# VectorE's low halves and results one slot later, and projection chunks as early as their ring allows

### What is the reference?

```python
# x: (8, 32, 32, 256); 7 x 7 windows of 8 x 8 pixels, stride 4; 8 heads of 32
def _L0_conv_ref(x, w_qkv, w_out, b_out, rel_h, rel_w):
    ...
    qkv = jnp.einsum('bnwlc,oc->bnwlo', xv, w_qkv)
    q, kk, v = jnp.split(qkv, 3, axis=-1)
    ...
    dots = jnp.einsum('bnwlhd,bnwmhd->bnwhlm', q, kk) * scale
    ...
    attn = jax.nn.softmax(dots, axis=-1)
    out = jnp.einsum('bnwhlm,bnwmhd->bnwlhd', attn, v).reshape(B, nH, nW, L, C)
    out = jnp.einsum('bnwlc,oc->bnwlo', out, w_out) + b_out
    ...
    res = jnp.zeros_like(x).at[:, Ai, Aj, :].add(out)
    return res
...
    x = x + _L0_conv_ref(_gn(x), L0_conv_w_qkv, L0_conv_w_out, L0_conv_b_out, L0_conv_rel_h, L0_conv_rel_w)
    x = x + _L1_conv_ref(_gn(x), L1_conv_global_feat, ...)
```

### Which lines change?

The four chunks of a band go, keys first, into the slots that begin with the last step of the band before the last (two, one, one); before, one chunk went into each slot and the rest into the last slot ahead of the band. ScalarE and VectorE take all of them in the slot of the projection, also for band 1. On VectorE the low half of the attention output of t-3 and the copy of a finished result move from the end of slot t to slot t+1, behind its maxima and subtraction and ahead of its inverse. For bands 2 to 6 the chunks stood in slots 3 to 6, 7 to 9, 10 to 13, 14 to 16 and 17 to 20; they stand now in 3 to 5, 6 to 8, 10 to 12, 13 to 15 and 17 to 19. Results are in slots 7, 10, 14, 17, 21 and 24, as before.

```diff
 def projected():
 
-    slots = {0: [(1, 0), (1, 1)], 1: [(1, 2)], 2: [(1, 3)]}
-    for band in range(2, BANDS):
-        chunks = [(band, n) for n in range(NS)]
-        for t in range(last_step(band - 2) + band % 2, first_step(band)):
-            slots[t] = [chunks.pop(0)]
-        slots[first_step(band) - 1] += chunks
+    slots = {}
+    for band in range(1, BANDS):
+        first = last_step(band - 2) if band > 1 else 0
+        slots |= {first: [(band, n) for n in CHUNKS[0:2]], first + 1: [(band, CHUNKS[2])], first + 2: [(band, CHUNKS[3])]}
     return slots
 
+CHUNKS = [2, 3, 0, 1]
 PROJECTED = projected()
-
-COPIED = PROJECTED | {0: [(1, 0)], 1: [(1, 1)], 2: [(1, 2), (1, 3)]}
...
             def project(b, n, use):
 
-                if n == 0:
+                if n == CHUNKS[0]:
                     pe.wait_ge(u_staged[b % U_RING], (b // U_RING + 1) * 16)
...
-                        pe.wait_ge(S["pj_copied"], USES[band, NS - 1] + 1 if band else NS)
+                        pe.wait_ge(S["pj_copied"], USES[band, CHUNKS[-1]] + 1 if band else NS)
...
             def projection_low(b, n, use):
 
-                dve.wait_ge(S["pj_hi"], b * NS + n + 1)
+                dve.wait_ge(S["pj_hi"], b * NS + CHUNKS.index(n) + 1)
...
+                if t >= NS:
+                    out_low(t - NS)
+                if t - 1 in RESULT_SLOT:
+                    copy_result(RESULT_SLOT[t - 1], USES[RESULT_SLOT[t - 1]])
                 if t >= 1:
                     invert(t - 1)
-                for band, n in COPIED.get(t, []):
+                for band, n in PROJECTED.get(t, []):
                     projection_low(band, n, USES[band, n])
-                if t >= 3:
+                if t == ALL_STEPS - 1:
+                    invert(t)
                     out_low(t - 3)
                 if t == ALL_STEPS - 1:
-                    invert(t)
-                if t in RESULT_SLOT:
                     copy_result(RESULT_SLOT[t], USES[RESULT_SLOT[t]])
                 rows_of_step(t)
...
-                for band, n in COPIED.get(t, []):
+                for band, n in PROJECTED.get(t, []):
                     copy_projection(band, n, USES[band, n])
```

### What does the profiler show before the change?

How to read it: one execution, slowest core, us unless ns; L and a number is a source line. 1 busy time by engine, 2 the same in 40 slices (tenths; PEclk the granted TensorE clock), 3 DMA queues, 4 the chain that set the end, 5 groups by cost and what they waited for, 6 DMA issues and landing times.

```text
span 358.1 us, 7338 instructions; the slowest of 8 cores (353.5 to 358.1 us)
## 1 busy us (share of the span) xinstructions
PE 320.4 (89%) x2604; PEld 184.9 (52%) x2604; DVE 268.2 (75%) x628; ACT 262.7 (73%) x777; POOL 243.2 (68%) x266
## 2 busy tenths in 40 slices
PE   4998988997999779899999998999899989997874
PEld 4884665655656556887332344434444435443433
DVE  2688777787788553365999869798889888988774
ACT  1247776876776655216946399999999999999992
POOL 6342876556553543867999606778787878787985
PEclk9999999999999898989999999999999999999999
DMA  6351040431303011103000000000000010000000
GB/s 144 122 108 43 4 46 3 86 56 32 58 0 59 1 31 31 32 0 90 0 0 23 2 0 24 2 22 16 24 15 22 16 24 16 22 17 23 15 4 29
DMA packets 9433, 11.26 MB, mean 31 GB/s; under 512 B 1578, under 2 KB 7604, under 8 KB 9396
## 3 DMA queue, kind: packets, MB, share of 16 engines
q1 hardware_dynamic: 8304, 10.17, 13.5%
q10 hardware_dynamic: 1092, 0.61, 0.7%
HBM read 3.69 MB, written 1.06 MB: 13 GB/s over the span
## 4 chain that ended last, share of the span: by engine, by line
PE 42%; ACT 31%; DVE 20%; DMA 3%; issue 3%
ACT junk L1360 11%; ACT z_ring L1372 8%; PE ps L799 6%; PE ps L678 4%; PE ps L486 4%; ACT big L1256 4%; DVE z_ring L1173 3%; PE ps L488 3%; PE ps L487 3%; DVE big L994 3%; DVE mx L993 2%; PE ps L795 2%; PE ps L493 2%; PE ps L854 2%; ACT big L1245 2%
## 5 line engine op out<-in xcount | busy, mean ns | idle before, releaser
L1520 POOL TENSOR_TENSOR acc<-z_ring,acc 128x512 f32<-128x512 f32 x69 | 87.9, 1273 | 23.0 <-ACT z_ring L1372 16.7
L1173 DVE SCALAR_TENSOR_TENSOR z_ring<-ps,ssq,rows_bc 128x256 f32<-128x256 f32 x208 | 86.3, 478 | 1.8
L1360 ACT ACTIVATE junk<-ps 128x256 f16<-128x256 f32 x208 | 80.7, 460 | 1.1 <-PE ps L857 0.8
L1372 ACT ACTIVATE z_ring<-z_ring 128x1024 f32<-128x1024 f32 x51 | 58.5, 1152 | 0.0
L1360 ACT ACTIVATION_READ_ACCUMULATOR junk<-ps 128x1 f32 x208 | 56.9, 286 | 0.0
L1453 POOL TENSOR_TENSOR big<-big,rz 128x512 f32<-128x512 f32 (+1 forms) x25 | 25.6, 1025 | 42.5 <-DVE rz L1008 42.4
L854 PE MATMUL ps<-big,ot 128*128 128x512 f16 x104 | 39.5, 380 | 7.1 <-DVE z_ring L1173 7.1
L855 PE MATMUL ps<-big,ot 128*128 128x512 f16 x104 | 39.4, 379 | 0.0
L1002 DVE TENSOR_TENSOR big<-ps,big 128x256 f16<-128x256 f32 (+1 forms) x25 | 10.4, 419 | 28.1 <-ACT big L1262 28.1
L1256 ACT ACTIVATE big<-ps 64x512 f32<-64x512 f32 x49 | 28.7, 585 | 3.2 <-PE ps L648 2.9
L1510 POOL TENSOR_TENSOR z_ring<-w_taps,feat 128x512 f32<-128x512 f32 x20 | 27.0, 1374 | 5.8 <-ACT feat L1299 5.8
(11 more groups left out here) (207 smaller groups left out, 814.5 us busy)
## 6 DMA issues: line engine op xcount, KB each, us to landing
z_ring<-z_ring SPq DMA_DIRECT2D x6, 256.0 KB, 4.2
ot_mix<-ot SPq DMA_DIRECT2D x16, 96.0 KB, 2.2
out<-out_sb SPq DMA_DIRECT2D x8, 128.0 KB, 2.1
feat<-in_w_qkv SPq DMA_DIRECT2D x1, 768.0 KB, 8.6
res_even<-z_ring SPq DMA_DIRECT2D x3, 256.0 KB, 4.0
w_taps<-taps_apart SPq DMA_DIRECT2D x12, 64.0 KB, 3.4
res_odd<-z_ring SPq DMA_DIRECT2D x3, 256.0 KB, 4.2
x_pix<-in_x ACTq DMA_DIRECT2D x4, 128.0 KB, 4.8
```

The costliest lines, as they stand in the source:

```text
L1173: last = V.scalar_tensor_tensor(z_ring[:, slot, u, at], ps[:, pair_bank(2 * p + u), at], ssq[:, slot, 2, n:n + 1], rows_bc[:, 0, :], ALU.m ...
L1360: last = A(junk[:, g % 4 * 2 + o, :], ps[:, pair_bank(g), o * C:(o + 1) * C], ACT.Square, accum_out=ssq[:, g // 2 % ZR, 0, n:n + 1])
L1372: A(z, z, ACT.Prelu, alpha=NEG_SLOPE).then_inc(S["l_ready"], 1)
L1520: G.tensor_tensor(acc[:, u, :], *terms, ALU.add).then_inc(S["l_added"], 1)
```

### How long did it take before?

| what | us |
| --- | --- |
| median of 3 runs (lowest, highest) | 358.33 (357.33, 378.44) |
| the profiled execution: its time, its span on the slowest core | 359.85, 358.1 |
| spans of the eight cores | 353.5 to 358.1 |
| busy over the span: TensorE, VectorE, ScalarE, GpSimd | 320.4, 268.2, 262.7, 243.2 |
| first and last start of the row maxima (L993), slots 0 and 24 | 28.1, 135.1 |
| VectorE idle ahead of the low half of the attention output (L1002), waiting for ScalarE's copy (L1262) | 28.1 |
| GpSimd idle ahead of the scaling (L1453), waiting for VectorE's inverse (L1008) | 42.4 |
| granted TensorE clock, 120 to 135 us | 0.87 |

### What did the forecast say?

With the ring gone, TensorE bounds slots with chunks: 87.5 us against about 100. Of 12.5 us, thin slots keep 3.5, VectorE lists 1 to 2; key chunks may add 1. About 8.5 us saved: 350 us, range 345 to 355.

### Faster or slower?

The edit saved 1.4% of the run time.

Six runs each gave 354.16 us after the change and 359.81 us before (medians); the ratio is 0.9857, 95% interval 0.9818 to 0.9897. One of the six runs of each kernel was in a slower state of the chip (385.16 and 378.44 us), and the ratio leaves it out. The time lies in the predicted range, near its upper end; the outcome that was given the highest chance, faster by over 2%, did not come.

A forecast was written before the change was run, and what follows sets the result against it.

The forecast's parts named there:

- faster by over 2%: Whole kernel: the outcome given the highest chance, 0.66, beside 0.29 for within 2% and 0.05 for slower.
- a ring through VectorE and ScalarE: Attention loop: low half waits for ScalarE's last copy, next maxima wait behind it; equal slots 3.94 us apart.
- the waits at a band's start: Band starts: scores no longer wait for the last query chunk, 1.5 us at 87.4 us; counted within the sum.
- The first slots: Start of the loop: the quicker key chunks in slot 0 may add 1 us of gain.
- TensorE's clock in the thin slots late in the loop: Strongest way to slower: longer TensorE pauses in thin slots lower its clock, 0.87 in 120 to 135 us, further; 361 us.
- 87.5 us of TensorE's own work: Slots 3 to 24: 22 x 2.28, 20 x 1.15 for chunks, 6 x 2.38 for output projections give 87.5 us.
- 3.5 us that the five slots without chunk or output projection keep: Five thin slots: chain of exponent, GpSimd half sums, VectorE inverse, GpSimd scaling estimated at 3.0 us; 3.5 us stay.
- VectorE's longer lists: Where query chunks meet row work and results, longer VectorE lists keep 1 to 2 us of the saving.
- about 100 us: Slots 3 to 24 before the change: put at about 100 us, against 87.5 us of TensorE work after.
- the 8.5 us forecast: Whole kernel: about 8.5 us saved, as not all of the loop's 12.5 us will come.
- The phases behind the loop: After the attention loop: these phases only shift.

### Why the time fell by 5 us and not by 8.5

**The main cause of the gain is VectorE's new order, and it is larger than the gain.** With that order alone, and every chunk left where it was, the kernel took 349.93 us beside 358.66 us before (ratio 0.9745, interval 0.9715 to 0.9775); the change as a whole took 354.16 us (ratio 0.9857, interval 0.9818 to 0.9897). By the ratios the order saves 9.1 us and the rest of the change takes 4.0 us back.

**That a ring through VectorE and ScalarE set the pace was right.** In 22 slots VectorE idled up to 1.8 us for ScalarE's last copy before it did the low half of the attention output, and only then took the next maxima. With the low half behind the maxima of the next slot, that idle time fell from 24.1 to 3.4 us between 26 and 140 us. With this order alone, slots 5, 12 and 19, with one chunk each, went from 3.93, 3.95 and 3.83 us to 3.36 us, which is TensorE's own work. More came from the slots ahead of a band's start, 5.1 of the 7.8 us that the loop lost. The new slots with the old order kept the ring (22.7 us idle) and took 362.15 us, 3.5 us more than before.

**That the earlier chunks take away the waits at a band's start was the step that failed.** The prediction counted the waits of the scores there, such as 1.5 us at 87.4 us, as something that goes with the change as a whole, and read that one as a wait for a query chunk. It was a wait for a key chunk, the last in the old order, and it was mostly a product of the ring: with VectorE's order alone these waits fell from 6.8 to 1.9 us, 1.25 us of them at slot 21, with every chunk where it was. After that, TensorE is busy in 43.84 of 44 us in the middle of the loop (39.29 before), and a chunk that moves forward only moves work. It leaves slots 9, 16 and 20 without a chunk, and there TensorE waits for probabilities or for VectorE: 2.74, 2.74 and 4.15 us, where scores, values, turning and sums alone are 2.2 us. With queries first and all else as changed, the kernel took 352.00 us against 349.93 us with the order alone, 2.2 us by the ratios; 0.6 us of these belong to slots 0 to 2, whose chunks are the same in both.

**The first slots were expected to gain up to 1 us, and they lost 0.7 us.** Slots 0 to 2 grew from 11.35 to 12.07 us. With queries first they took 11.97 us, and with the same chunks in these slots, but some of band 1's copied one slot later as before, 11.36 us. So the earlier copies lose 0.6 us even without keys first. Keys first with the copies of before was not tried.

**Keys first costs, through the slow chunk that it puts last.** A query chunk costs ScalarE two copies (1.16 us) and VectorE two low halves (1.27 us), a key chunk 0.63 us of each; with keys first the slow one is last, nearest to the scores that need it, and VectorE's list ahead of slot 20 takes 4.18 us beside TensorE's 3.36 us. With query chunks first and all else as changed the kernel took 352.00 us (ratio 0.9806), 1.8 us less. Where the last chunk also stands in the last slot ahead of its band, as in the old slots, the kernel with keys first took 356.31 us (ratio 0.9923, against 0.9745 for the order alone), 6.4 us more, of which 0.7 us fall in slots 0 to 2. Only there do the early slots earn something, 2.4 us: they put a slot or more between most slow chunks and their scores.

**The clock cost time in a place the prediction did not name.** It feared TensorE's clock in the thin slots late in the loop. There little changed: in slot 21 two of eight cores ran a part at 1.2 GHz after the change (6.2 us against 5.33), three before it (6.1 to 6.2 us against 4.61; the slowest core had a granted clock of 0.60 in 120 to 124 us). What is new lies behind the wait of 2.24 us for the last query chunk of band 1: three of eight cores ran a part of slot 3 at 1.2 GHz, 6.1 to 6.2 us against 4.50. Seven kernels were profiled, once each: in the three with a wait of 2.2 us there, 8 of 24 cores fell in slot 3, in the four with 1.02 us or less none of 32. With 14 matmuls on the identity in that wait, slot 3 took 4.50 us on all eight cores. This agrees with the Trainium skill, Perfetto Trace Analysis, Matmul Optimizations: TensorE "dynamically scales power based on utilization", so matmuls should come back to back. But slot 2 grew by 0.83 us and the total stayed at 353.69 us.

**How the sum came out.** For slots 3 to 24 after the change the prediction had 87.5 us of TensorE's own work, 3.5 us that the five slots without chunk or output projection keep, and 1 to 2 us for VectorE's longer lists: 92.5 us. On cores without a fallen clock they took 92.7 us, 87.4 us to the scores of slot 24 and 5.3 us for that slot. The own work was right: with the order alone these slots took 90.4 us, and TensorE waited in 3.0 us of them. The five thin slots, estimated at 3.0 us each, took 2.74, 2.74, 4.15, 2.23 and 3.45 us, 3.06 us on average; that the average held is luck, as the 4.15 us came from VectorE's list and not from the chain through GpSimd that the estimate was made of. The terms that were off are two others. The same slots before were put at about 100 us and took 98.3 us on such cores (99.1 us on the slowest), and slots 0 to 2 lost 0.7 us in place of the gain of 1 us. These two, about 1.7 us each, are the 3.4 us between the 8.5 us forecast and the 5.1 us measured. The phases behind the loop did not only shift: from the scores of slot 24 to the end a core took 222.8 to 225.6 us before and 222.8 to 224.3 us after.

That the order alone measured the very 350 us that were forecast is luck too, as the forecast was for the whole change. Against the order alone, the rest of the change costs 3.0 us on cores without a fallen clock (scores of slot 0 to scores of slot 24: 104.30 us before, 96.46 us with the order alone, 99.45 us after the change), 0.7 us in slots 0 to 2 and 0.5 to 0.6 us in each of slots 3 to 9, 10 to 16, 17 to 20 and 21 to 23. The fallen clock adds 1.7 us on the core that ended last in the profile. By the ratios, 4.0 us are given back.

### What carries over to other kernels?

When one engine waits for another's last item in each round and the next round hangs on it, move that item behind the first thing the next round needs. Then measure again before moving anything else: waits elsewhere may have been shadows of the same ring, and once the busiest engine is full, spreading its work so that no round is thin was worth more here than doing it early. Among pieces that are needed together, the order counts too: here it paid to put the one with the quickest way through the other engines last.

### What did the runs show of the hardware?

VectorE's sum for a row term, a 128x256 instruction that reads three operands in SBUF, took 0.48 and 0.52 us in the kernel before. In the change it took 1.02 and 1.03 us, both times beside a GpSimd sum, as the timelines of VectorE and of GpSimd on the slowest core show for the first:

```profile
110.34 1.02 DVE L982 SCALAR_TENSOR_TENSOR row_terms<-xn_lo,term_cols,xn_hi 128x256 f16<-128x256 f32 x1
```

```profile
110.36 0.72 POOL L1461 TENSOR_TENSOR big<-big 128x256 f32<-128x256 f32 x1
```

The Trainium skill, SBUF — State Buffer, Who interferes with whom, says that a VectorE instruction with two inputs in SBUF contends with a GpSimd instruction that reads SBUF. The half microsecond here agrees. Not every overlap costs that much: the instruction of 0.52 us before the change began 0.22 us into a GpSimd sum of 0.46 us, and was only 0.04 us longer than the one of 0.48 us, which began when no GpSimd sum ran. The half microsecond falls in slots 18 and 19, ahead of the slot 20 that took 4.15 us, and how much of that it causes was not tried. With VectorE's new order alone the instruction took 1.02 and 0.94 us as well, so it is not what sets the change apart from that kernel.
